# Turning the wide edge attributes beside the first neighbour sums of a graph network, instead of inside the edge sort

### What does this kernel compute?

```python
# layer 0: h = x @ W.T ; out = segment_sum(vals * h[col], row)      (32768 edges, fp32)
# layer 1: three attention rounds over the edges, edge attributes 32768 x 2
# layer 2: two graph convolutions
# layer 3: the only user of edge_attr (32768 x 64)
edge_feat = jnp.concatenate([x[src], x[dst], edge_attr], axis=-1)
h = mish(edge_feat @ W1 + b1)
messages = mish(h @ W2 + b2)
agg = jax.ops.segment_sum(messages, dst, num_segments=x.shape[0])
```

### What does the change do?

The splitting, turning and storing of the wide attributes leave the sort stage. They are put into the stage of the first sums, as one quad of chunks in every fourth step, beginning 40 steps after the first chunk: ScalarE makes the high part at step j + 40, VectorE the rest at j + 41, TensorE turns at j + 42 and ScalarE copies out at j + 43. The wide attributes are read back from memory in four parts at the head of that stage. The products of the sums use four PSUM banks instead of eight, and VectorE adds a product three steps after its chunk instead of four. ScalarE's index copies and its work on the attributes are in one program order. `back(k, u, late)` gives the chunk that lies `late` steps behind the current one, `run_steps` runs the steps and the added ones at the end. The buffers' allocation is left out below.

```diff
...
@@ -325,12 +320,6 @@
                 to = big[:, lo:lo + QUAD * P] if isinstance(n, int) else big[:, bass.ds(lo, QUAD * P)]
                 sp.dma_start(to, ring[:, h * QUAD * P:(h + 1) * QUAD * P]).then_inc(sem, 16)
-            def attr_store(k, u):
-                n = k * UQ + u
-                wait(sp, s_ev, n + 1)
-                to_memory(c.turned, n, c.eTs, u % 2, s_kept[u % 2])
-            run_steps(sp, NQ, attr_store, unroll=UQ)
-
             def hot_store(k, u):
                 if u % 2 == 1:
                     n, h = k * (UP // 2) + u // 2, (u // 2) % 2
@@ -370,14 +358,6 @@
                 nc.tensor.matmul(c.ps[:, 0, 0:T], c.upper[:, :], c.counts[:, :], start=True, stop=True)
                 nc.tensor.matmul(c.ps[:, 1, 0:T], c.ones[:, :], c.counts[:, :], start=True, stop=True).then_inc(s_tot, 1)
-            def attr_turn(k, u):
-                n = k * UQ + u
-                wait(pe, s_el, n + 1)
-                wait(pe, s_ev, n - 1)
-                for e in range(QUAD):
-                    last = nc.tensor.transpose(c.ps[:, B_A + u % 2, e * P:(e + 1) * P], c.ea2[:, u % 2, e, :], c.ident[:, :])
-                last.then_inc(s_tr, 1)
-            run_steps(pe, NQ, attr_turn, unroll=UQ)
             pe.wait_ge(s_pairs, 1)
             def hot_turn(k, u):
@@ -407,21 +387,6 @@
             act.wait_ge(s_fix, 1)
             nc.scalar.activation(c.recs3[:, :, 2:4], c.attr2[:, :].rearrange("p (j a) -> p j a", a=2), ACT.Copy).then_inc(s_put, 1)
             nc.scalar.activation(c.recs0_3[:, :, 2], c.weight[:, :], ACT.Copy).then_inc(s_put, 1)
-            act.wait_ge(s_all, 16)
-
-            def attr_copies(k, u):
-                n = k * UQ + u
-                if live(n, NQ):
-                    wait(act, s_tr, n - 1)
-                    nc.scalar.activation(c.ea2[:, u % 2, :, 0:EA].bitcast(F32R), attrs(n), ACT.Copy).then_inc(s_eh, 1)
-                n, v, r = back(k, u, 1, UQ)
-                if live(n, NQ):
-                    wait(act, s_tr, n + 1)
-                    wait(act, s_kept[v % 2], 16 * (r * (UQ // 2) + v // 2))
-                    nc.scalar.activation(c.eTs[:, v % 2 * QUAD * P:(v % 2 + 1) * QUAD * P].bitcast(F32R), c.ps[:, B_A + v % 2, :],
-                                         ACT.Copy).then_inc(s_ev, 1)
-            run_steps(act, NQ, attr_copies, lag=1, unroll=UQ)
-
             def hot_copies(k, u):
                 if u % 2 == 1:
                     n, h = k * (UP // 2) + u // 2, (u // 2) % 2
@@ -459,13 +424,6 @@
             move_pairs(nc, c, dve, c.chain)
             nc.vector.memset(c.blank[:, :], 0.0).then_inc(s_pairs, 1)
-            def attr_low(k, u):
-                n = k * UQ + u
-                wait(dve, s_eh, n + 1)
-                nc.vector.tensor_tensor(c.ea2[:, u % 2, :, EA:2 * EA], attrs(n), c.ea2[:, u % 2, :, 0:EA],
-                                        ALU.subtract).then_inc(s_el, 1)
-            run_steps(dve, NQ, attr_low, unroll=UQ)
-
             def hots(k, u):
                 q = k * UP + u
                 if live(q, NP):
@@ -901,12 +859,27 @@
 def stage_first_sums(nc, c, x):
+
     name = "L0"
     s = edge_sems(c, name)
     s_hot, s_add, s_zero = (c.sem(f"{name}_{n}") for n in ("onehot", "added", "zeroed"))
     s_x, s_head0 = c.sem("nodes_in"), c.sem("by_src_in")
     rec_i = c.rec0.bitcast(I32).rearrange("p (c w) -> p c w", w=SW)
-    LATE = 4
+    s_eh, s_el, s_tr, s_ev = (c.sem(f"attrs_{n}") for n in ("high", "low", "turned", "turned_copied"))
+    s_kept, s_part = [c.sem(f"attrs_stored{h}") for h in range(2)], [c.sem(f"attrs_in{n}") for n in range(4)]
+    LATE, SUMS, B_A, QUAD, NQ, OFF, PART = 3, 4, 4, 4, NCH // 4, 40, NCH // 4
+
+    def attrs(n):
+        lo = n * QUAD
+        w = c.wide[:, :].rearrange("p (c w) -> p c w", w=EA)
+        return w[:, lo:lo + QUAD, :] if isinstance(n, int) else w[:, bass.ds(lo, QUAD), :]
+
+    def quad(k, u, late):
+
+        j, v, r = back(k, u, late)
+        if not live(j, NCH) or v % 4:
+            return None
+        return r * 2 + v // 4, v // 4, r
     def source(n, half):
         lo = n * half
@@ -916,7 +889,22 @@
         def _(sp):
             sp.dma_start(c.rec0[:, :], c.by_src.rearrange("(p c) w -> p (c w)", p=P)).then_inc(s_head0, 16)
             sp.dma_start(c.X.rearrange("p (t d) -> p t d", t=T), x.rearrange("(t p) d -> p t d", p=P)).then_inc(s_x, 16)
+            for n in range(4):
+                sp.dma_start(c.wide[:, n * PART * EA:(n + 1) * PART * EA].rearrange("p (c w) -> p c w", w=EA),
+                             c.by_dst.rearrange("(p c) w -> p c w", p=P)[:, n * PART:(n + 1) * PART, HW:RW]).then_inc(s_part[n], 16)
             sp.wait_ge(s_x, 16)
+
+            def store(k, u):
+                q = quad(k, u, OFF + 4)
+                if q:
+                    n, h, _ = q
+                    wait(sp, s_ev, n + 1)
+                    lo = n * QUAD * P
+                    to = c.turned[:, lo:lo + QUAD * P] if isinstance(n, int) else c.turned[:, bass.ds(lo, QUAD * P)]
+                    sp.dma_start(to, c.eTs[:, h * QUAD * P:(h + 1) * QUAD * P]).then_inc(s_kept[h], 16)
+            run_steps(sp, NCH, store, lag=OFF + 4)
+            for h in range(2):
+                sp.wait_ge(s_kept[h], 16 * (NQ // 2))
         @block.gpsimd
         def _(pool):
@@ -925,18 +913,51 @@
         @block.scalar
         def _(act):
             act.wait_ge(s_head0, 16)
-            copy_indices(nc, c, act, NCH, source, s)
+            half = U // 2
+
+            def step(k, u):
+                if live(k * U + u, NCH) and u % half == 0:
+                    h = u // half
+                    for v in range(u, u + half):
+                        wait_apart(act, s.got[v], 16 * k, s.copier)
+                    nc.scalar.activation(c.idx[:, h * half:(h + 1) * half], source(k * 2 + h, half),
+                                         ACT.Copy).then_inc(s.idx, 1)
+                q = quad(k, u, OFF)
+                if q:
+                    n, h, _ = q
+                    if isinstance(n, int) and n == 0:
+                        for part in range(4):
+                            act.wait_ge(s_part[part], 16)
+                    wait(act, s_tr, n - 1)
+                    nc.scalar.activation(c.ea2[:, h, :, 0:EA].bitcast(F32R), attrs(n), ACT.Copy).then_inc(s_eh, 1)
+                q = quad(k, u, OFF + 3)
+                if q:
+                    n, h, r = q
+                    wait(act, s_tr, n + 1)
+                    wait(act, s_kept[h], 16 * r)
+                    nc.scalar.activation(c.eTs[:, h * QUAD * P:(h + 1) * QUAD * P].bitcast(F32R), c.ps[:, B_A + h, :],
+                                         ACT.Copy).then_inc(s_ev, 1)
+            run_steps(act, NCH, step, lag=OFF + 3)
         @block.tensor
         def _(pe):
             def step(k, u):
                 i = k * U + u
-                wait(pe, s_hot, i + 1)
-                wait(pe, s_add, i - U + 1)
-                wait(pe, s.got[u], 16 * (k + 1))
-                nc.tensor.matmul(c.ps[:, u, :], c.hot[:, u, :], c.G[:, u, 0:D],
-                                 start=True, stop=True).then_inc(s.used, 1)
-            run_steps(pe, NCH, step)
+                if live(i, NCH):
+                    wait(pe, s_hot, i + 1)
+                    wait(pe, s_add, i - SUMS + 1)
+                    wait(pe, s.got[u], 16 * (k + 1))
+                    nc.tensor.matmul(c.ps[:, u % SUMS, :], c.hot[:, u, :], c.G[:, u, 0:D],
+                                     start=True, stop=True).then_inc(s.used, 1)
+                q = quad(k, u, OFF + 2)
+                if q:
+                    n, h, _ = q
+                    wait(pe, s_el, n + 1)
+                    wait(pe, s_ev, n - 1)
+                    for e in range(QUAD):
+                        last = nc.tensor.transpose(c.ps[:, B_A + h, e * P:(e + 1) * P], c.ea2[:, h, e, :], c.ident[:, :])
+                    last.then_inc(s_tr, 1)
+            run_steps(pe, NCH, step, lag=OFF + 2)
         @block.vector
         def _(dve):
@@ -957,9 +978,15 @@
                     acc = tile_of(c.ACC, t)
                     wait(dve, s.used, j + 1)
                     wait(dve, s_add, j)
-                    nc.vector.tensor_tensor(acc, acc, c.ps[:, slot, :], ALU.add).then_inc(s_add, 1)
+                    nc.vector.tensor_tensor(acc, acc, c.ps[:, slot % SUMS, :], ALU.add).then_inc(s_add, 1)
+                q = quad(k, u, OFF + 1)
+                if q:
+                    n, h, _ = q
+                    wait(dve, s_eh, n + 1)
+                    nc.vector.tensor_tensor(c.ea2[:, h, :, EA:2 * EA], attrs(n), c.ea2[:, h, :, 0:EA],
+                                            ALU.subtract).then_inc(s_el, 1)
             by_src = Tiles(nc, dve, c.tiles_src, 0, NCH, LATE)
-            run_steps(dve, NCH, step, lag=LATE)
+            run_steps(dve, NCH, step, lag=OFF + 1)
 @stage
...
```

(14 more changed lines are left out.)

### Where does the old version spend its time?

How to read it: one execution, slowest core, us unless ns; L and a number is a source line. 1 busy time by engine, 2 the same in 40 slices (tenths; PEclk the granted TensorE clock), 3 DMA queues, 4 the chain that set the end, 5 groups by cost and what they waited for, 6 DMA issues and landing times. The chain is left out here.

```text
span 6452.2 us, 92323 instructions
## 1 busy us (share of the span) xinstructions
PE 5105.2 (79%) x17000; PEld 2839.5 (44%) x17001; DVE 4656.0 (72%) x11881; ACT 2427.3 (38%) x5285; POOL 3295.3 (51%) x3264
## 2 busy tenths in 40 slices
PE   0008988678888778887788866888866999999989
PEld 0007822234444344443344431232233777777754
DVE  5014477369999889998898987747732788888865
ACT  0004300124444234443344441010011888888854
POOL 4777477184443744445644425737702655555500
PEclk9999999789999999999999988999987999999999
DMA  4023277215554155552355536747723666666610
GB/s 135 28 93 136 97 222 208 82 60 149 144 146 131 50 143 145 141 147 70 104 146 145 143 108 177 208 132 209 208 71 105 147 131 131 131 131 130 131 62 25
DMA packets 334629, 823.38 MB, mean 128 GB/s; under 512 B 61426, under 2 KB 79218, under 8 KB 334276
## 3 DMA queue, kind: packets, MB, share of 16 engines
q0 software_dynamic: 211712, 596.42, 36.3%
q1 hardware_dynamic: 122820, 225.90, 10.7%
HBM read 722.36 MB, written 99.73 MB: 127 GB/s over the span
## 5 line engine op out<-in xcount | busy, mean ns | idle before, releaser
L1048 POOL DMA_INDIRECT G<-table_att,idx x864 | 823.2, 953 | 1106.6 <-PE ps L1091 950.3
L1091 PE MATMUL ps<-G,Wt 128*128 128x512 f32 x1728 | 853.6, 619 | 2.0 <-DVE ACC L1185 2.0
L878 PE MATMUL ps<-G,hot 128*128 128x512 f32 x1088 | 591.8, 633 | 207.3 <-DMA G<-table,idx 189.6
L815 POOL DMA_INDIRECT G<-table,idx x544 | 514.6, 946 | 372.3 <-ACT idx L803 206.5
L1145 DVE TENSOR_TENSOR S<-ps,G 128x512 f32<-128x512 f32 x864 | 589.7, 683 | 107.6 <-issue 89.4
L1073 PE MATMUL ps<-XRh,oT 128*128 x864 | 435.1, 504 | 291.9 <-DVE S L1145 217.0
L1149 DVE SCALAR_TENSOR_TENSOR S<-S,attB 128x512 f32<-128x512 f32 x864 | 598.1, 693 | 0.0
L1105 ACT ACTIVATE Wt<-ps 128x256 f32<-128x256 f32 x432 | 165.5, 383 | 1059.7 <-PE ps L1082 1059.5
L895 DVE TENSOR_TENSOR ACC<-ACC,ps 128x512 f32 x544 | 374.3, 688 | 197.7 <-PE ps L878 190.4
L1591 POOL DMA_INDIRECT X<-table_xr,idxr x272 | 431.7, 1587 | 96.4 <-issue 79.6
L1583 POOL DMA_INDIRECT X<-table,idxl x272 | 271.9, 1000 | 369.9 <-PE ps L1604 304.7
(11 more groups left out here) (314 smaller groups left out, 12332.0 us busy)
## 6 DMA issues: line engine op xcount, KB each, us to landing
oT<-hots_turned SPq DMA_DIRECT2D x216, 256.0 KB
hots_turned<-hTs SPq DMA_DIRECT2D x72, 256.0 KB
attrs_turned<-eTs SPq DMA_DIRECT2D x68, 256.0 KB, 2.0
eT<-attrs_turned SPq DMA_DIRECT2D x136, 128.0 KB, 3.0
G<-table_att,idx POOLq DMA_INDIRECT x864, 3.4
table_att<-out SPq DMA_DIRECT2D x48, 260.0 KB, 2.0
by_dst<-pads SPq DMA_DIRECT2D x17, 560.0 KB, 7.1
wide<-by_dst SPq DMA_DIRECT2D x1, 9520.0 KB
```

What stands on the lines that cost most here:

```text
L815: pool.indirect_dma_start(out=c.G[:, u, 0:width], out_offset=None, in_=table, in_offset=bass.IndirectOffsetOnAxis(ap=c.idx[:, u:u + 1], ax ...
L878: nc.tensor.matmul(c.ps[:, u, :], c.hot[:, u, :], c.G[:, u, 0:D], start=True, stop=True).then_inc(s.used, 1)
L1048: pool.indirect_dma_start(out=c.G[:, v, 0:TW], out_offset=None, in_=table, in_offset=bass.IndirectOffsetOnAxis(ap=c.idx16[:, v:v + 1], axis=0)
L1091: last = nc.tensor.matmul(c.ps[:, B_O + b, :], c.Wt[:, b, e * P:(e + 1) * P], c.G[:, 2 * v + e, 0:D], start=(e == 0), stop=(e == 1))
```

### How fast was the old version?

| | before |
|---|---|
| median of 3 runs | 6447.21 us (6446.82 to 6448.31) |
| profiled execution | 6454.08 us |
| its span in the trace | 6452.2 us |
| granted TensorE clock, mean | 0.953 |
| TensorE matmul / VectorE / ScalarE / GpSimd busy | 79% / 72% / 38% / 51% |
| sort stage, from the start to the last instructions | 0 to about 797 us |
| first sums, 272 chunks | about 798 to 1150 us |
| from 850 to 1100 us, in 50 us: GpSimd transfers | 40 to 41 |
| the same stretch: DMA engines' busy share | 0.69 to 0.71 |

### Faster or slower?

The edit cost 4.5% of the run time.

The changed kernel takes 6734.61 us (median of 4 runs, 6733.86 to 6738.25) against 6447.01 us for the kernel before (4 runs, 6444.42 to 6448.31): a ratio of 1.0448, 95% interval 1.043 to 1.0466, so 287.6 us slower. Its profiled execution has a span of 6733.2 us (before: 6452.2 us).

A forecast was written before the change was run, and what follows sets the result against it. The prediction took ScalarE's program order to bound the first sums by making each four-chunk round serial: 6447 - 55 (sort stage) + 268 (rounds) + 30 (tail) + 15 (read) = 6705 us, given as 6700 us, range 6615 to 6780.

The forecast's parts named there:

- the mechanism: First sums: ScalarE's index copies stand behind a copy-out waiting on chunk i-2's product, so gathers cannot run ahead; slower, chance 0.93.
- the rounds: First sums, chunks 43 to 272: 57 serial rounds of four chunks, 9.7 us in place of 5.0, 268 us lost.
- the read: Head of the first sums: attributes read in 256-byte pieces beside the gathers; the wait at step 40 costs about 15 us.
- the tail: After the last gather of the first sums: eleven quads left, in series at about 2.7 us each, 30 us.
- the part up to the sums: Sort stage: without the attributes GpSimd's scatter ends it near 738 us, some 55 us saved, not 98.
- The turns and the handover to ScalarE: Within a serial round: TensorE's turns put at 1.0 us, with some 0.6 us for all handovers of the round.
- the start of the gathers after the index copy: Within a serial round: no term of its own, part of some 0.6 us put down for handovers.
- busy time is not the danger: First sums: a quad adds only about 1 us on TensorE, 0.6 us on ScalarE and 0.4 us on VectorE.

### Why was the prediction right, and where its terms were off?

The main cause: ScalarE does the index copies of the gathers and the copy-out of the turned attributes in one program order, and the copy-out waits for TensorE's turns behind the product of chunk i-2. The indices of chunks i to i+3 are copied only after that, so GpSimd, which has eight slots to gather into ahead of TensorE, starts chunk i only when TensorE is past chunk i-2. The round of gather, product, turns, copy-out and index copy became serial: 10.40 us for four chunks, 5.05 before, 299.8 us in 56 rounds. Two runs show it from both sides. With the copy-out, and the store that follows it, moved four steps later and nothing else, the changed kernel took 6441.32 us, the time of the kernel before (6444.27 us). With ScalarE's wait for the product of chunk i-2 alone put into the kernel before, ahead of the index copies, and none of the work, it took 6739.47 us, 295 us more.

- The forecast was 6700 us, in a range of 6615 to 6780, slower for this reason; 6734.61 us was measured, and the mechanism was the one named. The terms missed in both directions: the rounds (32 us) and the read (15 us) came out longer than forecast, the tail (7 us) and the part up to the sums (3 us) shorter, and the untouched rest was 14 us shorter; part of the closeness is that these cancel. The Trainium skill, "TensorE: Matmul & The Clock Gate", section "Architectural detail: the array is 16× 32×32, not 1× 128×128", calls ScalarE's queue strict first in, first out. By that rule an index copy can't pass a waiting copy-out, and the trace agrees: ScalarE waited 55 times, about 9 us each, before a copy-out, and at 1100 us the index copy starts 0.5 us after the start of a copy-out that had waited 9.02 us.
- The sort stage was to save some 55 us, and not the 98 us that the attributes took there; 58.0 us were measured. The one-hots moved up by 97 us (794 to 697 us), but GpSimd's scatter, at 733 us as before, took over as the last to finish.
- The round was put at 9.7 us and the loss at 57 x 4.7 = 268 us. It was 10.40 us and 299.8 us; this term was mis-sized by 32 us. From the first gather's issue to the end of the third product the forecast had 2.5 + 3.7 + 1.1 = 7.3 us, the third transfer as the limit and products at the full clock. In the changed kernel's round at 1101 us TensorE starts 3.47 us after the first gather's issue (1101.89 to 1105.36) and needs 4.5 us for three products, 8.0 us together. After 4.4 us of idleness it has 0.54 of its clock from 1105.36 to 1107.40 us, and 0.69 from there to 1109.90 us, so the products end later than the transfers would demand. At the full clock the kernel before did a product in 1.1 us, so an estimated 3.3 us for three. That the clock is the missing 0.7 us is read from these rows; no run here kept the full clock in a serial round. The turns and the handover to ScalarE took less (0.5 us for 1.0), the start of the gathers after the index copy more (1.0 us for 0.6).
- The wait for the attributes, read back at the head of the sums, was put at 15 us. With this read alone added to the kernel before it took 24.9 us more; in the changed kernel the stretch from the first index copy to gather 44 grew by 30.2 us. The attributes (8704 KB, in pieces of 256 bytes), x itself (4096 KB) and 44 gathers (256 KB each) did not fit into the 58.4 us that this stretch took before: from 743.87 to 826.60 us the DMA engines were busy throughout. The forecast took its size from the load of the edge attributes at the start of the program (8192 KB landed in 41.6 us) and called that the other direction; it too goes from memory into SBUF. The stretch moved 296 GB/s with the engines full, where the kernel before moved 374 GB/s with them full, from 803 to 813 us, at the load of x. The Trainium skill, "DMA: Bandwidth & Descriptors", section "Specifications", asks for at least 512 bytes a transfer for the full rate. The two rates agree with that; no run here changed the size of the pieces alone.
- The eleven quads left after the last gather were put at 30 us; they cost 22.8 us. Most took 2.57 us in series (ScalarE's copies of the high part at 1428.98 and 1431.55 us), but the first of them ran beside the last sums.
- The rest of the program, which the change does not touch, came out 13.7 us shorter in the profiled execution, and the sum had no term for it. In the profiled executions of all six kernels this stretch took between 5278 and 5292 us, with the same instructions. The profiled execution of the kernel before was 7.1 us slower than its median, so part of the 13.7 us may be the spread of single executions; the cause is open.
- That busy time is not the danger in the sums was right: four PSUM banks alone in the kernel before gave 6444.57 us (6444.27 without), and with all the work present but the copy-out four steps later a round takes 5.40 us, 20 us more than before in all over the stretch.

The move itself is thus worth next to nothing even without the serial round: the 58 us saved in the sort stage are paid back, in the kernel with the later copy-out, by the read (25.9 us up to gather 44), the busier rounds (20 us) and the quads after the last gather (17 us).

### What carries over to other kernels?

An engine that feeds a gather should not wait, in its program order, for a recent step of that gather's consumer. Look for the distance in steps between such a wait and the newest result that it needs: when it is shorter than the number of buffers, it sets the lead of the pipeline in their place. Here a distance of two chunks with eight slots cost 299.8 us, and four steps more in one index took back 293 us, though ScalarE still waited for the turns. Before work is moved into a stage with idle engines, write down for each engine what stands ahead of its critical instruction; shares of busy time (ScalarE was busy for 11.7 of 283 us of the sums before) say nothing of that.

### What did the runs show of the hardware that was not expected?

The serial stage paid twice on TensorE: it waited, and then it multiplied at a lower clock. With ScalarE's wait alone added to the kernel before, the granted clock from 862 to 1441 us was 0.70 on average, and 1.00 in the kernel before for the same work. In the stretch from 900 to 1440 us TensorE was idle 52 times for more than 3 us before a burst of products; 39 of these bursts began at 0.50, the lower level of 1.2 GHz, and the other 13 at the full clock and fell within the burst. Over its first 4.5 us every one had 0.50 to 0.64. In the kernel before no idle stretch of that length stands between 900 and 1140 us.

With the turns added, in the changed kernel, the mean was 0.82 and the round as long (10.40 and 10.33 us). The rows of one round of each show where the extra work went: from TensorE's first matmul three products took 4.5 us in the changed kernel, and 5.9 us until ScalarE's copy with the wait alone, so the turns and the copy-out, some 1.2 us, fitted in without a longer round. Why the clock was granted sooner there is not shown. First the clock in the first part of one burst of the changed kernel:

```profile
1105.36:1107.40 2.04, 2.04 (x3) 0.86 (x4) 0.00 (x1) 0.00 (x0) 1.01 (x2) 0.54 0.68 211
1107.40:1109.90 2.50, 2.50 (x6) 0.92 (x5) 1.03 (x2) 0.00 (x0) 0.00 (x0) 0.69 0.39 107
```

Then the table by stretches over all 56 rounds (length; busy us of PE, PEld, DVE, ACT and POOL; granted clock, DMA share, GB/s), first the wait alone, then (last fence) the changed kernel:

```profile
862.40:1441.10 578.70, 332.99 (x448) 120.33 (x448) 210.70 (x449) 11.65 (x56) 213.31 (x224) 0.70 0.35 101
```

```profile
832.40:1414.90 582.50, 328.17 (x673) 131.67 (x672) 229.37 (x505) 62.15 (x168) 217.61 (x225) 0.82 0.41 126
```
